# Unused matmuls in the waits of the prologue, the second attention and the router

## What was changed

A helper issues n matmuls of a 128 x 128 by a 128 x 256 float16 operand, both the constant `ones` read as float16. They write PSUM banks whose contents are not needed at that point, and nobody reads the results. The helper is called in eight places (that with five matmuls runs twice), 112 matmuls in all.

```diff
+            ones16 = ones[:, :].bitcast(F16)
+
+            def stay_busy(n, at):
+
+                for _ in range(n):
+                    mm(bk(at, 2 * P), ones16[:, 0:P], ones16)
...
                     if first and k == 0:
+                        stay_busy(44, WEIGHED)
                         pe.wait_ge(wlo_ready, 2)
...
             pe.wait_ge(wT_ready, 5)
+            stay_busy(12, 2)
...
-            ins.then_inc(kv_ps, 1)
+                if g == 3:
+                    ins.then_inc(kv_ps, 1)
+                    stay_busy(12, 3)
+                elif g > 0:
+                    stay_busy(5, 1)
             pe.wait_ge(feat_ready, 8)
...
             ins.then_inc(at_ps, 1)
+            stay_busy(6, 4)
             pe.wait_ge(atT_ready, 1)
...
             mm(bk(3, D), ones[0:1, :], b_sb[:, :], False, True).then_inc(sa_ps, 1)

+            stay_busy(10, 7)
             transpose_tokens(2, 4)
...
             ins.then_inc(lg_ps, 1)
+            stay_busy(7, 7)
             pe.wait_ge(mask_ready, 1)
             mm(bk(6, NE), upper[:, :], lg[:, 4, :]).then_inc(rank_ps, 1)
+            stay_busy(11, 7)
             pe.wait_ge(comb_ready, 1)
```

## The computation

```python
x = x + xattn(layernorm(x), ctx, Wq, Wk, Wv, Wo)      # 16 heads of 64, softmax over 12,544 rows
# second attention
q, k, v = split(layernorm(x) @ W_qkv.T)               # 16 heads of 16
q_p, k_p = elu(q @ proj) + 1, elu(k @ proj) + 1       # 128 features a head
x = x + ((q_p @ (k_p.T @ v)) / (q_p @ k_p.sum())) @ W_out.T + b_out
# router and experts
logits = layernorm(x) @ gate_w.T                      # top 1 of 16 experts, capacity 10
dispatch = einsum('sec,sd->ecd', sec_mask, tokens)
h = gelu(einsum('ecd,edf->ecf', dispatch, w1))        # 256 -> 1024
x = x + einsum('sec,ecd->sd', combine_weights, einsum('ecf,efd->ecd', h, w2))
```

## Where the time went without the edit

| what | value |
|---|---|
| time, median of 3 runs | 977.06 us (974.71 to 978.75) |
| the profiled execution's own time | 977.7 us |
| span of that execution | 975.9 us |
| granted TensorE clock, mean | 0.969 |
| TensorE busy (matmuls) | 895.7 us, 92% of the span |
| ScalarE busy | 714.3 us, 73% |
| VectorE busy | 631.6 us, 65% |
| share of the chain that ended last | TensorE 62%, issue 10%, ScalarE 10%, DMA 6%, VectorE 6% |

### Profiler output for the unedited kernel

One profiled execution on the slowest core, in us unless ns is written; L12 is line 12 of the kernel. 1 busy time (PEld: TensorE's weight loads), 2 busy tenths in 40 slices (PEclk: granted clock), 3 DMA queues, 4 the chain that ended last, 5 costly groups with the idle time before them and its releaser, 6 DMA issues.

```text
span 975.9 us, 24564 instructions
## 1 busy us (share of the span) xinstructions
PE 895.7 (92%) x9284; PEld 504.3 (52%) x9284; DVE 631.6 (65%) x1342; ACT 714.3 (73%) x975; POOL 575.0 (59%) x379
## 2 busy tenths in 40 slices
PE   4699999999999999999999999999999999965496
PEld 3245555555555455555555555555455555555343
DVE  6666766766676667766677666776667767643442
ACT  4588788878888787888778778878688787754231
POOL 2095775867668576685866758577485766550000
PEclk9899999999999999999999999999999999987599
DMA  7069799897998969988696997959889697989586
GB/s 247 1 125 210 145 192 187 149 198 149 202 186 149 183 138 207 172 161 164 118 209 114 179 154 135 196 110 206 121 139 192 111 182 135 160 172 403 204 303 220
DMA packets 497345, 169.14 MB, mean 173 GB/s; under 512 B 460881, under 2 KB 492386, under 8 KB 497250
## 3 DMA queue, kind: packets, MB, share of 16 engines
q1 hardware_dynamic: 497250, 167.70, 84.2%
HBM read 51.92 MB, written 0.13 MB: 53 GB/s over the span
## 4 chain that ended last, share of the span: by engine, by line
PE 62%; issue 10%; ACT 10%; DMA 6%; DVE 6%; POOL 5%; SPq 0%; ACTq 0%; DVEq 0%; POOLq 0%
PE pair L977 61%; ACT late_mem L577 7%; DMA late_mem<-Pall 5%; POOL Pall L498 4%; DMA late_mem<-in_L_ffn_w_dram 1%; ACT Vall L543 1%; POOL late_mem L489 1%; DVE columns L735 1%; DVE Vall L761 1%; DMA late_mem<-in_ctx_dram 1%; DVE pair L807 0%; DVE pair L810 0%; DVE Pall L887 0%; ACT late_mem L538 0%; ACT late_mem L533 0%
## 5 line engine op out<-in xcount | busy, mean ns | idle before, releaser
L977 PE MATMUL pair<-late_mem 128*128 128x448 f16 (+1 forms) x2520 | 533.3, 368 | 9.7 <-DVE late_mem L750 9.3
L498 POOL TENSOR_TENSOR Pall<-late_mem,Pall 128x1792 f16<-128x1792 f32 x112 | 401.7, 3586 | 237.6 <-ACT Pall L607 121.4
L977 PEld LDWEIGHTS pair<-late_mem 128*128 128x128 f16 x2520 | 238.8, 99 | 287.6 <-issue 27.8
L761 DVE SCALAR_TENSOR_TENSOR Vall<-pair,Vall 128x512 f16<-128x512 f32 x196 | 129.0, 687 | 210.1 <-ACT Vall L543 210.1
L577 ACT ACTIVATE late_mem<-pair,negmax,columns 128x896 f32<-128x896 f32 x224 | 233.2, 1096 | 3.6 <-DVE negmax L815 3.4
L538 ACT ACTIVATE late_mem<-pair 128x448 f16<-128x448 f32 x222 | 120.5, 543 | 135.9 <-PE pair L977 134.6
L607 ACT CAST Pall<-late_mem 128x1792 f16<-128x1792 f32 x112 | 191.1, 1706 | 0.1
L977 PEld LDWEIGHTS pair<-Vall,late_mem 128*128 128x128 f16 x4704 | 156.5, 98 | 41.0 <-issue 18.5
L977 PE MATMUL pair<-Vall,late_mem 128*128 128x65 f16 (+1 forms) x4704 | 160.9, 193 | 11.0 <-DMA late_mem<-Pall 6.5
L977 PE MATMUL pair<-late_mem,qT 64*128 64x448 f16 (+1 forms) x1392 | 154.1, 359 | 11.8 <-issue 3.9
L807 DVE TENSOR_REDUCE pair<-pair 128x1 f32<-128x896 f32 x112 | 122.9, 1097 | 38.5 <-PE pair L977 38.3
(11 more groups left out here) (165 smaller groups left out, 381.1 us busy)
## 6 DMA issues: line engine op xcount, KB each, us to landing
late_mem<-in_L_ffn_w_dram SPq DMA_DIRECT2D x18, 1024.0 KB, 11.3
late_mem<-in_ctx_dram SPq DMA_DIRECT2D x14, 896.0 KB, 6.1
early<-in_L_ffn_w_dram SPq DMA_DIRECT2D x10, 1024.0 KB, 6.9
late_mem<-Pall SPq DMA_TRANSPOSE x224, 4.2
early<-in_L_xattn_Wk_dram SPq DMA_DIRECT2D x1, 1024.0 KB, 7.6
early<-in_L_xattn_Wq_dram SPq DMA_DIRECT2D x1, 1024.0 KB, 9.5
early<-in_L_xattn_Wv_dram SPq DMA_DIRECT2D x1, 1024.0 KB, 11.5
Wo_sb<-in_L_xattn_Wo_dram SPq DMA_DIRECT2D x1, 1024.0 KB
```

The lines of the kernel that those rows point to most:

```text
L498: pool.tensor_tensor(P_part[b][1], P32[b], P_part[b][0], ALU.subtract).then_inc(plo_ready, 1)
L761: v.scalar_tensor_tensor(value_at(V_lo, half, j, DH), projected(at), KV_SCALE, value_at(V_hi, half, j, DH), ALU.mult, ALU.subtract).then_i ...
L977: return pe.matmul(out_, lhsT, rhs, start=start, stop=stop, skip_group_check=True)
```

## Timing with the edit

Faster: a run takes 1.1% less time than it did.

With the change the kernel takes 966.94 us (median of 4 runs, 965.26 to 967.45), before 977.31 us (median of 4 runs, 974.71 to 978.75). The ratio is 0.9894 with a 95% interval of 0.9869 to 0.9918: 10.4 us, or 1.1%, faster.

A forecast was written before the change was run, and what follows sets the result against it. Almost all of the span was taken to be the unchanged loop over the context. Gains of 2.0 us in the prologue and 8.0 in the tail made -10 us; 70% of that gave 970 us, range 965 to 976.

The forecast's parts named there:

- The second attention's projections: Tail, behind the loop: 3.8 us of projections at clock 0.50 were to be halved, a gain of 1.9 us.
- The dispatch and the first expert product: Tail: 2.1 us of dispatch and 2.8 of expert products at half clock were to gain 1.0 and 1.4 us.
- The attention products: Tail, second attention: 3.2 us at clock 0.50 were to be halved, a gain of 1.6 us.
- the output projection: Tail, behind the second attention: 2.6 us at clock 0.50 were to be halved, a gain of 1.3 us.
- 70% of the sum: Share of the -10 us counted on, since attention might stay at half clock and short bursts might not hold it in the router.
- The router's small products: Tail, between output projection and expert products: about 1.7 us were to be halved, a gain of 0.8 us.
- The prologue: Ahead of the loop: 44 unused matmuls keep the clock full for 4.0 us of value projections, a gain of 2.0 us.
- the loop over the context, which the change leaves alone: Almost all of the span; no gain of its own was forecast there, and it was to keep the prologue's 2.0 us.
- The forecast's other side: Added instructions bring two stalls like ScalarE's 4.28 us onto TensorE's path, clock hardly moving: 982 us; slower by over 0.5%: 0.07.
- the full sum of 10: Prologue's 2.0 us and the tail's 8.0 us together, before only 70% was taken.

## Review

### Why the prediction was right, and where its sum was not

The main cause of the 10.4 us is the granted clock of TensorE. Its mean rose from 0.969 to 0.981; worked out as 1 minus the clock times the span, the time lost to the lower clock fell from 30.3 us (27 executions of the kernel before) to 18.8 us (4 executions after), which is 11.5 us. That sum also counts the lower clock in waits, where it costs nothing. Counted only while TensorE's needed matmuls ran, the loss fell from 20.0 to 9.9 us between the two profiled executions, 10.1 us of the 11.1 by which the span shrank: 0.3 up to the end of the first chunk, 3.4 in the loop over the context, and 6.3 behind it. With only the matmuls behind the loop 6.2 of the 11.5 us went, and the kernel took 972.06 us against 976.80. With the same 112 matmuls cut to one column each, so that the instructions stay and the work goes, the loss stayed at 29.7 us, the projections of the second attention, the dispatch and the first expert product ran near half clock as before, and 973.87 us were measured: the tail's gain comes from the work.

The prediction was 970 us, with 965 to 976 as its range, and 966.94 us came out. The direction held, and so did the mechanism in two of its places, the projections and the dispatch with the first expert product; in the others it brought little, and a part of the gain came from a place that the forecast had left out. Point by point:

- The second attention's projections were to gain 1.9 us by the full clock. They did: 2.04 us, at a granted clock of 1.00.
- The dispatch and the first expert product were to gain 1.0 and 1.4 us. They did: 2.18 us together, and it passed to the end, since the weight loads stand still until that product frees their buffers.
- The attention products (1.6 us) and the output projection (1.3 us) were to gain if all went well, and 70% of the sum were taken because they might not. They gained 0.15 us together. The products ran at 0.51, about as before: ScalarE stood still for 4.24 us ahead of the last feature as it had for 4.28, until its next instructions had been fetched, and though twelve unused matmuls filled 2.7 us of that wait, TensorE waited another 2.6 us behind them.
- The router's small products were to gain 0.8 us. They gained nothing: the clock stayed at 0.50 from the output projection to past 914 us, though TensorE was busy in most of that stretch.
- The prologue was to give 2.0 us, by 44 matmuls that keep the clock up until the value projections start. The 44 took 4.98 us (4.7 in the sum) and ended at 31.0 us, ahead of the needed work, as forecast, but in the profiled execution the gain was mis-sized: 0.3 us. The clock was full while TensorE waited and fell as the projections began. In the profile of the kernel with these 44 alone it did not fall, and the first chunk took 61.70 us in place of 63.50, 1.8 us less, which is the forecast size. It is a gain of some executions; how many, the profiles on record do not tell.
- The step that failed is "the loop over the context, which the change leaves alone", as a statement about its time. In the profiled pair 5.35 us of the 11.1 us came from it, all where TensorE goes back to the head of the loop. Before, it stood still there for 1.94 and 1.95 us in two of five crossings with nothing but its own next instruction to wait for, the clock fell to 0.50 behind each stop, and 1.7 us were lost each time; after, the same crossings had stops of 1.14 and 0.97 us and no fall of the clock. So 3.4 of the 5.35 us are the clock, and nearly all of the rest are the shorter stops. The stops are TensorE's wait for its own instructions: it went on 1.7 to 1.9 us after a packet of the instruction queue had ended, in 36 of the 40 jumps back of all eight profiles.
- That the loop's part is more than chance is shown by the kernel with the 44 prologue matmuls alone, 4.3 us faster by its median. Its ratio is 0.9952 (0.9929 to 0.9975), and even the lower end of the gain, 2.4 us, is more than the 1.8 us which the value projections gave in its profile. Cut to one column, the 44 still made the kernel faster (ratio 0.9981, 0.9966 to 0.9996, about 1.9 us), while the same work in 22 wide matmuls gave 0.9988 (0.9973 to 1.0003). The excess at all jumps back was 13.1, 10.5 and 10.3 us in the three profiles without a matmul added ahead of the loop, 5.6 to 8.5 us in the five with some; without the 1.7 us for each fall of the clock (two, one and none in the three, none in the five) the three still have 9.7, 8.8 and 10.3. That the instructions ahead of the loop move its code to a place where the jump back costs less fits this, but no run moved the code by itself in other steps; and by the ratios 2.8 us of the 4.7 for the 44 need their work, which the 22 wide ones did not bring. The intervals, 2.4 to 6.9 us with the work and 0.4 to 3.3 without, overlap, so that this split is not sure either. How the two act together stays open.
- The last expert product ran at 0.51 before and at 1.00 after, for 1.25 us, which the forecast did not have. In the kernel with only the matmuls behind the loop it had lost the full clock again (0.70 from 964 to 969 us); in the one with only the twelve before the projections and the eleven before the dispatch it had it (the stretch took 39.25 us, before 40.88). So it is not a sure part of the gain.
- The forecast's other side was that the added instructions would bring two more stops like ScalarE's 4.28 us. They did not come: no stretch behind the loop grew by more than 0.48 us. In the kernel with only the twelve and the eleven, the added matmuls did delay a needed one, by about 0.3 us.

The parts missed on the minus side (attention, output projection, router, most of the prologue: about 5.3 us of the full sum of 10) were made up by the loop and the last expert product, 6.1 us net. In the profiled pair the forecast's own places gave 4.7 us, where it had counted on 7 after its discount. Without the 6.1 us the time would have been near 973 us, still inside the range. That it came within about 3 us of the forecast owes much to the loop, which the forecast had put at nothing: luck, so far as the number goes.

### What to carry to other kernels

Unused matmuls in a wait can be worth about half of what the TensorE work behind it takes at half clock, if that work is on the chain that sets the end and the clock is full when it starts. The clock at which the unused ones begin matters for their own length: the twelve ahead of the projections began at full clock in two kernels, took 1.48 us, and the clock held; in a third they began at half clock, took 2.74 us, delayed what they were to help, and did not help it. It does not settle the outcome, though: those ahead of the dispatch began at half clock in three kernels, and the first expert product behind them had the full clock in two. Judge such a change by the times of many executions rather than by one profile, since which of the stretches gets the full clock differs between executions, and do not take the mean clock for the gain, since it counts the waits too; and test with the same instructions at one column, which tells their work from their place in the code.

### What the runs showed of the hardware

- The fall of the clock does not follow from the length of the wait alone. After the same 44 unused matmuls and 2.8 us of waiting the clock fell in the profile of the whole change (0.57 over the next 4 us) and stayed at 1.00 in that of the kernel with the 44 alone, whose projections began 0.25 us later. Stops of 1.94 and 1.95 us in the loop were followed by 3.4 us at 0.50; one of 2.03 us at the fifth jump back, in the run that kept only the twelve before the projections and the eleven before the dispatch, was not. The Trainium skill, "TensorE: Matmul & The Clock Gate", section "What's actually happening", says that the activity monitor runs freely and does not start anew with the kernel, so that the point of change varies; the two executions do not contradict it.
- A busy TensorE does not always get the full clock at once: between 906 and 914 us of the profile after it was busy for 7.5 of 8 us, and the granted clock was 0.50 throughout; it rose at 914.8 us.
- A jump back to the head of the loop cost 1.1 to 4.2 us over the 58.4 us of a chunk in the traces of before and after. Of the 3.6 and 4.2 us of the two behind which the clock fell, 1.7 us each were the slower clock.
- Engines stop for their own instructions, and the traces show it: TensorE went on 1.7 to 1.9 us after a 16,384-byte packet of the instruction queue in 36 of 40 jumps back, and ScalarE, which stood still for 4.20 to 4.33 us at the same instruction in all eight profiles, 1.22 to 1.24 us after one of 8,192 bytes. Where the packet had ended 3.3 us or more before the first instruction behind the jump (the other four), the jump cost 0.2 to 0.4 us.
- 44 matmuls of one column (1.25 us of work, in a wait) ahead of the loop made the kernel about 1.9 us faster (0.4 to 3.3).
